# Graph layer pair on one core: first pass in 512-column panels, four of ten row groups turned in 32x32 blocks on VectorE

## The chip, the core and the metric

The kernel runs on one core of a Trainium2 chip. The metric is the device time of one execution in microseconds (us), taken as the median of several runs. One further execution was recorded by the hardware profiler; all rows below come from it. Engines are named as in the profile: PE (TensorE; PEld is its weight load), DVE (VectorE), ACT (ScalarE), POOL (GpSimd), SP (SyncE, which here issues transfers). Times in rows are us from the start of the span unless marked ns.

## The reference, cut to what matters

`x` is 5120 x 64, `adj` is 5120 x 5120 (105 MB in float32, on DRAM).

```python
u = par_u[0]*par_u[1] * (diag_u[:, None] * ego_u @ W_u) + ego_u     # rows 0..2047 of x
i = par_i[0]*par_i[1] * (diag_i[:, None] * ego_i @ W_i) + ego_i     # the other rows
e = jnp.concatenate([u, i], axis=0)
h = adj @ (adj.T @ e)                                               # both products read adj
out = layernorm(h) * ln_gamma + ln_beta + x
x = layernorm(x + out)
u_comm = adj @ (x @ B.T) - jnp.sum(adj, axis=1, keepdims=True) * (x @ B.T)
x = layernorm(x + tanh([x, t] @ W1 + b1) @ W2 + b2 + u_comm)
```

## The kernel before, in words

The first pass makes h and reads adj once. It goes over panels of W = 256 columns of adj (NB = 20 blocks J). A panel is loaded as ten row groups of G = 4 times 128 rows (`raw`, ten slots, one per group; L267 to L277, rows of 1 KB into 128 partitions, 512 KB a load). For a column block, y = adj[:, block].T @ e is summed over all 40 row tiles, and then adj[:, block] @ y is added into h. The second product contracts over columns, so it wants the panel transposed.

PE does, per block and group: eight 128x128 transposes of raw into PSUM (`turn_tiles`, L673 to L683), the product of raw with E into the yT bank (`mm_y`, L685 to L693; four float32 products of 256 columns, two instructions each), and, one block behind, the product of the transposed tiles AT with y (`mm_h`, L702 to L714). Once per block it turns yT into y (`turn_y`, L695 to L700). ACT copies the turned tiles from PSUM into AT (L334, 128x1024 a copy) and yT from PSUM (L323). DVE copies y (L524) and adds each mm_h result into hT (L530). `block_products` (L716) writes out PE's order: turn group g, [at g = 0 turn y], E product of g, AT product of g + 1. The block J = 0 is peeled (L727 to L740): it interleaves the making of E (`mm_e`, L665; `turn_xs`, L654) with turning and the E products. A loop runs J = 1 to 19. SP reloads a raw slot as soon as the E product of that group is done (wait on `p1_done`, L276).

The tail takes the last AT products inside `ROUNDS` of layer norms and small products (L793 to L805; `centre_h` L751 first). The second pass then reads adj again, in pieces of 32-partition quarters (`load_quarter`, L216; rows of 2560 bytes), which DVE turns in 32x32 blocks (L640), and PE multiplies them (L844). SP loads the quarters 0 and 1 of a piece (partitions 0 to 63), ACT the quarters 2 and 3; ACT issues its first ones only after the rounds. Its buffer `raw2` lies where the first pass's buffers were, so `wait_slot` (L219) holds the first four pieces back: by the progress of E products for n = 0 and 1, of AT products for n = 2 and 3.

Of the kernel before, what the change touches and what calls it, by code (L numbers as in the profile page):

```python
# [29 lines left out]
P = 128  # L30
# [8 lines left out]
W = 256  # L39
# [4 lines left out]
RAW = NG  # L44
HN = G * P // 2

# [25 lines left out]
BANK_YT, BANK_Y = 0, 1  # L72
BANK_T = 2
BANK_P2 = 6
# [11 lines left out]
def build(nc, x, adj, W_u, diag_u, par_u, W_i, diag_i, par_i, ln_gamma, ln_beta, t, B, W1, b1, W2, b2, out):  # L86
    ctx = ExitStack()
    with ctx:
# [37 lines left out]
        yT = sb("yT", [P, W])  # L126
        y = sb("y", [P, CH, D])
# [5 lines left out]
        with ExitStack() as first:  # L133

            raw = sb("raw", [P, RAW, G, W], scope=first)
            AT = sb("AT", [P, NG, CH, G * P], scope=first)
            E = sb("E", [P, T, D], scope=first)

# [7 lines left out]
        with ExitStack() as second:  # L146
            raw2 = sb("raw2", [P, SLOTS, RB, QW], scope=second)
            tt = sb("tt", [P, TBUF, TJ, ROWS2], scope=second)

            Z = sb("Z", [P, T, D], scope=second)  # L150
            Zm = sb("Zm", [P, SETS, D], scope=second)
            xS = sb("xS", [D, SETS, Q, BLK], scope=second)
            a = sb("a", [P, 2, G, D], scope=second)
            sq = sb("sq", [P, 2, G, D + 1], scope=second)
            sums = sb("sums", [P, G], scope=second)
            sqsum = sb("sqsum", [P, 2, G], scope=second)
            rstd = sb("rstd", [P, 2, G], scope=second)
            x1 = sb("x1", [P, 2, G, D], scope=second)

            ot = sb("ot", [P, G2, OC], scope=second)  # L160
            oz = sb("oz", [P, G2, D], scope=second)
            o = sb("o", [P, G2, D], scope=second)
            osq = sb("osq", [P, G2, D], scope=second)
            ovar = sb("ovar", [P, 3, G2], scope=second)
            eps_t = sb("eps_t", [P, G2], scope=second)
# [12 lines left out]
        hT_zeroed, scratch_zeroed = sem("hT_zeroed"), sem("scratch_zeroed")  # L178
        t_done, at_ready = sem("t_done"), sem("at_ready")
        p1_done, yT_copied, y_turned = sem("p1_done"), sem("yT_copied"), sem("y_turned")  # L180
# [24 lines left out]
        out_v = out.rearrange("(t p) d -> p t d", p=P)  # L205
        x_v = x.rearrange("(t p) d -> p t d", p=P)
# [11 lines left out]

        def wait_slot(eng, n):  # L219

            if n >= SLOTS:
                eng.wait_ge(tt_made, TPP * (n - SLOTS + 1))
            else:
                free = p1_done if n < SLOTS // 2 else p2_done
                eng.wait_ge(free, 2 * (NG * (NB - 1) + (n % 2 + 1) * NG // 2))
# [22 lines left out]
        def _(sp):  # L248
# [18 lines left out]
            def load_block(J, peeled):  # L267
                first_col = J * W if peeled else sp.snap(J * W)
                for g in range(NG):
                    if peeled and 1 <= g < len(X_PARTS):  # L270
                        load_x(g)
                    if peeled and g == NG // 2:
                        load_consts()
                    s = g % RAW
                    if not peeled:
                        sp.wait_ge(p1_done, 2 * (NG * (J - 1) + g + 1))  # L276
                    sp.dma_start(raw[:, s, :, :], adj_cols[:, g, :, bass.ds(first_col, W)]).then_inc(raw_in[s], 16)  # L277

# [6 lines left out]
            with sp.Fori(1, NB) as J:  # L285
                load_block(J, False)

# [16 lines left out]
        def _(act):  # L304
# [15 lines left out]
            def copy_yT(J):  # L320

                act.wait_ge(p1_done, 2 * NG * J)
                act.copy(yT[:, :], ps[:, BANK_YT, 0:W]).then_inc(yT_copied, 1)  # L323

            def keep_tiles(J, peeled):
                for g in range(NG):
                    if peeled and g + 2 < NG:
                        copy_xsT(g + 2)
                    n = NG * J + g
                    act.wait_ge(t_done, n + 1)  # L330
                    if not peeled:
                        act.wait_ge(p2_done, 2 * (NG * (J - 1) + g + 1))
                    b0 = BANK_T + g % 2 * CH
                    act.copy(AT[:, g, :, :], ps[:, b0:b0 + CH, :]).then_inc(at_ready, 1)  # L334

# [3 lines left out]
            with act.Fori(1, NB) as J:  # L339
                copy_yT(J)  # L340
                keep_tiles(J, False)
            copy_yT(NB)


# [146 lines left out]
        def _(dve):  # L491
# [28 lines left out]
            def make_y(J):  # L520

                dve.wait_ge(y_turned, J)
                yv = ps[:, BANK_Y, 0:CH * D].rearrange("p (k d) -> p k d", d=D)
                dve.tensor_copy(y[:, :, :], yv).then_inc(y_ready, 1)  # L524
# [18 lines left out]
            for g in range(NG - 1):  # L543
                make_e(g + 1)
                if g == NG // 2:
                    make_consts()
                if g + 3 < NG:
                    scale_x(g + 3)
                if g + 2 == NG:
                    dve.wait_ge(e_made, NG)  # L550
                    dve.memset(hT[:, 0:SCRATCH], 0.0).then_inc(scratch_zeroed, 1)
# [12 lines left out]
            dve.tensor_copy(out_sel[:, D:OC], add_halves[:, D - 1:D]).then_inc(sel_made, 1)  # L564
            dve.wait_ge(hT_zeroed, 1)
            dve.wait_ge(scratch_zeroed, 1)

            def block_work(J):
                make_y(J)
                for g in range(NG):  # L570
                    add_h(J, g)

            with dve.Fori(1, NB) as J:
                block_work(J)
            make_y(NB)
# [53 lines left out]
            for n in range(PIECES * NG2):  # L629
                slot = n % SLOTS  # L630
                dve.wait_ge(raw2_sp[slot], 32 * (n // SLOTS + 1))
                dve.wait_ge(raw2_act[slot], 32 * (n // SLOTS + 1))
                if n == 0:
                    dve.wait_ge(p1_done, 2 * NG * NB)
                for h in range(TPP):
                    v = n * TPP + h
                    if v >= TBUF:
                        dve.wait_ge(tt_read, 2 * (v - TBUF + 1))
                    blocks = raw2[:, slot, :, h * TJ * BLK:(h + 1) * TJ * BLK].rearrange("p b (j c) -> p j b c", c=BLK)
                    dve.transpose(tt[:, v % TBUF, :, :].rearrange("p j (b r) -> p j b r", r=BLK), blocks).then_inc(tt_made, 1)  # L640
# [3 lines left out]
        def _(pe):  # L644
# [28 lines left out]
            def turn_tiles(J, g, peeled):  # L673

                n = NG * J + g
                pe.wait_ge(raw_in[g], 16 * (J + 1))
                if not peeled or g >= 2:
                    pe.wait_ge(at_ready, n - 1)
                for k in range(CH):
                    for r in range(G):  # L680
                        ins = pe.transpose(ps[:, BANK_T + g % 2 * CH + k, r * P:(r + 1) * P],  # L681
                                           raw[:, g, r, k * P:(k + 1) * P], ident[:, :])
                ins.then_inc(t_done, 1)  # L683

            def mm_y(g):  # L685

                for r in range(G):
                    i = g * G + r
                    half = r % 2 * D
                    ins = pe.matmul(ps[half:half + D, BANK_YT, 0:W], E[:, i, :], raw[:, g, r, :],  # L690
                                    start=(i < 2), stop=(i >= T - 2))
                    if r >= G - 2:
                        ins.then_inc(p1_done, 1)  # L693

            def turn_y(J):  # L695
                pe.wait_ge(yT_copied, J)
                for k in range(CH):
                    ins = pe.matmul(ps[:, BANK_Y, k * D:(k + 1) * D], yT[:, k * P:(k + 1) * P], add_halves[:, :],  # L698
                                    start=True, stop=True)
                ins.then_inc(y_turned, 1)  # L700

            def mm_h(J, g):  # L702
# [3 lines left out]
                pe.wait_ge(at_ready, NG * (J - 1) + g + 1)  # L706
                if g >= 2:
                    pe.wait_ge(h_added, NG * (J - 1) + g - 1)
                for c in range(2):
                    for k in range(CH):  # L710
                        ins = pe.matmul(ps[k * D:(k + 1) * D, BANK_P2 + g % 2, c * HN:(c + 1) * HN], y[:, k, :],  # L711
                                        AT[:, g, k, c * HN:(c + 1) * HN], start=True, stop=True)
                        if c:
                            ins.then_inc(p2_done, 1)  # L714

            def block_products(J):  # L716
                for g in range(NG):
                    turn_tiles(J, g, False)
                    if g == 0:
                        turn_y(J)  # L720
                    mm_y(g)
                    if g == 0:
                        mm_h(J, 0)
                    if g + 1 < NG:
                        mm_h(J, g + 1)

            for g in range(NG):  # L727
                if g == 0:
                    turn_tiles(0, 0, True)
                if g + 1 < NG:  # L730
                    mm_e(g + 1)
                if g:
                    turn_tiles(0, g, True)
                pe.wait_ge(e_made, g + 1)
                mm_y(g)
# [13 lines left out]
            def centre_h(g):  # L749

                pe.wait_ge(h_added, NG * (NB - 1) + g + 1)  # L751
                if g >= 2:
                    pe.wait_ge(h_scaled, g - 1)
                elif g == 0:
                    pe.wait_ge(at_ready, NB * NG)
# [76 lines left out]
            pe.wait_ge(h_added, NG * NB)  # L832
# [41 lines left out]
```

## Time and profile before

| what | value |
|---|---|
| three runs | 1048.80, 1058.79, 1061.53 us; median 1058.79 |
| the profiled execution | 1060.78 us, of which the span (first to last instruction) is 1059.0 |
| busy share of the span | PE 87%, DVE 38%, ACT 26%, POOL 9% |
| HBM read | 211.26 MB, 201 GB/s over the span |

How to read it: the slices divide the span into 40 equal parts and give the busy share in tenths. The chain of waits follows the last instruction back to what released it. A row of the stretch table gives, for one stretch, the busy time and count of each engine, PE's granted clock (1.00 is 2.4 GHz, 0.50 is 1.2 GHz), the mean busy share of the 16 DMA engines and what they moved. Busy times of pipelined matmuls overlap, so durations in sequence are read from the chain of waits, and rates from starts.

### The profile page before, as it was taken

The numbers are of one execution on the slowest core, as the hardware profiler recorded it, in microseconds if no ns is written. First come the engines' busy times: TensorE is split into PE (matmuls) and PEld (weight loads), VectorE is DVE, ScalarE is ACT, GpSimd is POOL, SyncE is SP. The second block draws the span as 40 slices with busy tenths as digits, with TensorE's granted clock in tenths as the row PEclk, the third lists the DMA queues.
The fourth block names the chain that finished last, engine by engine and source line by source line (L and its number), as shares of the span: only waits on it lengthen the run. The fifth ranks groups of instructions, "written<-read, shape, count | busy, mean of one in ns | idle before, by whom it ended". The sixth has DMA issues, their size and how long they took to land.

```text
span 1059.0 us, 17760 instructions
## 1 busy us (share of the span) xinstructions
PE 917.1 (87%) x7062; PEld 614.6 (58%) x7062; DVE 407.3 (38%) x416; ACT 270.3 (26%) x422; POOL 99.7 (9%) x182
## 2 busy tenths in 40 slices
PE   6889999999999999999999999997766666566665
PEld 4566666666666666666666667784434344343443
DVE  1122222222222222222222237358665465565664
ACT  1333333333333333333333334410000000000000
POOL 3210000000000000000000016301101101101012
PEclk9999999999999999999999999869988888888877
DMA  8545565555555556555555352499999999999991
GB/s 226 153 139 179 179 186 172 178 178 178 178 178 178 179 178 188 171 178 178 178 178 177 116 100 51 86 238 323 318 318 295 284 260 289 284 287 289 296 277 26
DMA packets 161457, 213.01 MB, mean 201 GB/s; under 512 B 17964, under 2 KB 120468, under 8 KB 161428
## 3 DMA queue, kind: packets, MB, share of 16 engines
q1 hardware_dynamic: 139312, 160.11, 52.3%
q10 hardware_dynamic: 22116, 52.49, 18.0%
q8 instruction: 21, 0.34, 0.1%
q14 instruction: 8, 0.07, 0.0%
HBM read 211.26 MB, written 1.31 MB: 201 GB/s over the span
## 4 chain that ended last, share of the span: by engine, by line
PE 67%; DMA 25%; DVE 3%; SPq 2%; issue 1%; ACT 1%; POOL 1%; ACTq 0%; POOLq 0%; DVEq 0%
DMA raw<-in_adj_dram 25%; PE ps L681 20%; PE ps L690 19%; PE ps L711 16%; PE ps L844 3%; DVE tt L640 2%; PE ps L813 2%; SPq L217 2%; PE ps L665 1%; PE ps L789 1%; PE ps L776 1%; PE ps L781 1%; PE ps L698 1%; PE ps L654 1%; PE ps L758 1%
## 5 line engine op out<-in xcount | busy, mean ns | idle before, releaser
L844 PE MATMUL ps<-tt,Zm 128*64 128x256 f32 x1600 | 223.6, 441 | 114.4 <-DVE tt L640 113.1
L334 ACT COPY AT<-ps 128x1024 f32<-128x1024 f32 x200 | 202.7, 1013 | 365.8 <-PE ps L681 306.5
L530 DVE TENSOR_TENSOR hT<-hT,ps 128x512 f32<-128x512 f32 x200 | 137.5, 687 | 373.2 <-PE ps L711 373.2
L640 DVE STREAM_TRANSPOSE tt<-raw 128x2560 f32<-128x2560 f32 x80 | 222.5, 2822 | 139.4 <-DMA raw<-in_adj_dram 122.4
L844 PEld LDWEIGHTS ps<-tt,Zm 128*64 128x64 f32 x1600 | 137.5, 159 | 194.1 <-issue 112.3
L681 PE MATMUL ps<-ident,raw 128*128 128x128 f32 x1600 | 221.1, 282 | 2.0 <-DVE out_sel L564 2.0
L690 PE MATMUL ps<-raw,E 128*64 128x256 f32 x1600 | 220.4, 397 | 0.0
L681 PEld LDWEIGHTS ps<-ident,raw 128*128 128x128 f32 x1600 | 173.6, 142 | 75.8 <-issue 75.2
L711 PE MATMUL ps<-AT,y 128*64 128x256 f32 x1600 | 204.1, 380 | 0.4 <-DVE y L524 0.4
L711 PEld LDWEIGHTS ps<-AT,y 128*64 128x64 f32 x1600 | 114.5, 138 | 58.0 <-issue 0.7
L690 PEld LDWEIGHTS ps<-raw,E 128*64 128x64 f32 x1600 | 98.2, 138 | 61.5 <-issue 31.8
L401 ACT COPY ot<-ps 128x130 f32<-128x130 f32 x20 | 5.4, 268 | 204.3 <-PE ps L822 204.3
L439 POOL MEMSET sq<- 128x520 f32 x1 | 0.5, 531 | 564.6 <-PE ps L690 564.6
L471 POOL TENSOR_TENSOR oz<-Z,ot 128x128 f32<-128x128 f32 x20 | 8.0, 402 | 308.7 <-ACT ot L401 308.7
L397 ACT COPY accT<-ps 128x256 f32<-128x256 f32 x20 | 7.4, 372 | 92.0 <-PE ps L844 92.0
L524 DVE COPY y<-ps 128x128 f32<-128x128 f32 x20 | 5.9, 293 | 54.0 <-PE ps L698 54.0
L445 POOL TENSOR_TENSOR rstd<-sqsum,minus_half 128x4 f32<-128x4 f32 x20 | 20.0, 1012 | 14.8 <-DVE sqsum L578 14.8
L513 DVE SCALAR_TENSOR_TENSOR E<-ps,pp,X 128x256 f32<-128x256 f32 x10 | 4.8, 484 | 39.5 <-PE ps L665 39.5
L406 ACT ACTIVATE osq<-o 128x64 f32<-128x64 f32 x40 | 9.9, 248 | 31.2 <-POOL o L478 31.2
L813 PE MATMUL ps<-BTc,xS 64*128 64x64 f32 x80 | 17.3, 418 | 0.0
L813 PEld LDWEIGHTS ps<-BTc,xS 64*128 64x128 f32 x80 | 17.1, 330 | 0.1
L318 ACT COPY hT<-ps 64x512 f32<-64x512 f32 x10 | 5.8, 579 | 40.5 <-PE ps L654 40.5
(77 smaller groups left out, 336.7 us busy)
## 6 DMA issues: line engine op xcount, KB each, us to landing
raw<-in_adj_dram SPq DMA_DIRECT2D x200, 512.0 KB, 3.5
raw<-in_adj_dram SPq DMA_DIRECT2D x80, 640.0 KB, 24.0
raw<-in_adj_dram ACTq DMA_DIRECT2D x80, 640.0 KB, 16.8
out_dram<-X SPq DMA_DIRECT2D x20, 64.0 KB, 26.2
X<-in_x_dram SPq DMA_DIRECT2D x1, 512.0 KB, 7.5
X<-in_x_dram SPq DMA_DIRECT2D x1, 384.0 KB, 8.8
X<-in_x_dram SPq DMA_DIRECT2D x1, 256.0 KB, 6.6
X<-in_x_dram SPq DMA_DIRECT2D x1, 128.0 KB, 2.3
```

Source lines behind the costliest of these rows:

```text
L217: eng.dma_start(raw2[q * BLK:(q + 1) * BLK, n % SLOTS, :, :], quarter(n, q)).then_inc(landed, 16)
L334: act.copy(AT[:, g, :, :], ps[:, b0:b0 + CH, :]).then_inc(at_ready, 1)
L445: pool.tensor_tensor(rstd[:, ln, :], sqsum[:, ln, :], minus_half[:, :], ALU.pow).then_inc(ready, 1)
L530: dve.tensor_tensor(cols, cols, ps[:, BANK_P2 + g % 2, :], ALU.add).then_inc(h_added, 1)
L640: dve.transpose(tt[:, v % TBUF, :, :].rearrange("p j (b r) -> p j b r", r=BLK), blocks).then_inc(tt_made, 1)
L654: ins = pe.transpose(ps[0:D, BANK_XST, r * P:(r + 1) * P], xs[:, g % 2, r, :], ident[:, :])
L665: ins = pe.matmul(ps[:, BANK_E, r * D:(r + 1) * D], xsT[:, r * P:(r + 1) * P], w[:, :], start=True, stop=True)
L681: ins = pe.transpose(ps[:, BANK_T + g % 2 * CH + k, r * P:(r + 1) * P], raw[:, g, r, k * P:(k + 1) * P], ident[:, :])
L690: ins = pe.matmul(ps[half:half + D, BANK_YT, 0:W], E[:, i, :], raw[:, g, r, :], start=(i < 2), stop=(i >= T - 2))
L711: ins = pe.matmul(ps[k * D:(k + 1) * D, BANK_P2 + g % 2, c * HN:(c + 1) * HN], y[:, k, :], AT[:, g, k, c * HN:(c + 1) * HN], start=True, s ...
L813: ins = pe.matmul(ps[:, BANK_ZM + b % 2, i * D:(i + 1) * D], xS[:, b * ZB + i, :, :].rearrange("k q c -> k (q c)"), BTc[:, :], start=True, ...
L844: ins = pe.matmul(acc(m)[half:half + D, :], Zm[:, k, :], tt[:, v % TBUF, i, :], start=(k < 2), stop=(k >= SETS - 2))
```

## The change

A panel has 512 columns (ten blocks, nine in the loop). Row groups 0, 3, 6 and 9 are no longer turned on PE: their panel is loaded a second time, by fourths of 128 columns, each fourth into 32 partitions of `rawq` (four slots, each half of a group's 512 rows; rows of 512 bytes, 128 KB a load), and DVE turns it in 32x32 blocks into VT. SP issues fourths 0 and 1, ACT 2 and 3. Since VT's rows are in another order than AT's, y is made in two orders (yT and y get a second index). mm_h now sums four column chunks in PSUM, so DVE adds into h ten times per 512 columns, where it was twenty. PE's order within a group becomes: turn g (six groups), AT product of g, E product of g. ACT copies y where DVE did. `raw` has five slots of 512 columns. In the second pass the first piece is held back until the AT products of the tail have begun, the third and fourth until the ninth of them. The diff, cut:

```diff
-W = 256
+W = 512
-RAW = NG
+RAW = NG // 2
+TURN_AT = {0: 2, 3: 5, 6: 8, 9: 9}
+PGROUPS = [g for g in range(NG) if g not in TURN_AT]
+HALVES = 2
+RQ = 4
+QC = W // 4
+RB1 = G * P // HALVES // 32
...
+        adj_v = adj.rearrange("(m b r) c -> r m b c", b=RB1, r=BLK)
+        def load_vgroup(eng, J, first_col, v, quarters, landed):
+            for h in range(HALVES):
+                u = HALVES * v + h
+                slot = u % RQ
+                if not (isinstance(J, int) and HALVES * NV * J + u < RQ):
+                    eng.wait_ge(vt_made, HALVES * NV * J + u - RQ + 1)
+                for q in quarters:
+                    src = adj_v[:, VGROUPS[v] * HALVES + h, :, bass.ds(first_col + q * QC, QC)]
+                    eng.dma_start(rawq[q * BLK:(q + 1) * BLK, slot, :, :], src).then_inc(landed[slot], 16)
...
-                free = p1_done if n < SLOTS // 2 else p2_done
-                eng.wait_ge(free, 2 * (NG * (NB - 1) + (n % 2 + 1) * NG // 2))
+                if n == 0:
+                    eng.wait_ge(vt_made, HALVES * NV * NB)
+                eng.wait_ge(p2_done, 2 * (NG * (NB - 1) + (2, 5, 9, 9)[n]))
...
# SP, load_block(J), per group g
-                        sp.wait_ge(p1_done, 2 * (NG * (J - 1) + g + 1))
+                        sp.wait_ge(p1_done, 2 * (NG * J + g - RAW + 1))
                     sp.dma_start(raw[:, s, :, :], adj_cols[:, g, :, bass.ds(first_col, W)]).then_inc(raw_in[s], 16)
+                    if not peeled and g == 1:
+                        load_vgroup(sp, J - 1, sp.snap((J - 1) * W), NV - 1, (0, 1), rawq_sp)
+                    if g >= RAW and g - RAW < NV - 1:
+                        load_vgroup(sp, J, first_col, g - RAW, (0, 1), rawq_sp)
...
# ACT, per block
+                if not peeled:
+                    load_vgroup(act, J, first_col, 0, (2, 3), rawq_act)
+                    copy_yT(J)
+                    copy_y(J)
                 for g in range(NG):
...
+                    if g in PGROUPS:
+                        if not peeled:
+                            act.wait_ge(p2_done, 2 * (NG * (J - 1) + g + 1))
+                        for u in range(2):
+                            act.wait_ge(t_done, 2 * n + u + 1)
+                            b0 = BANK_T + 2 * u
+                            act.copy(AT[:, PGROUPS.index(g), 2 * u:2 * u + 2, :],
+                                     ps[:, b0:b0 + 2, :]).then_inc(at_ready, 1)
+                    if g == 0:
+                        load_vgroup(act, J, first_col, 1, (2, 3), rawq_act)
+                    if g == 4:
+                        load_vgroup(act, J, first_col, 2, (2, 3), rawq_act)
+                    if g == 6:
+                        load_vgroup(act, J, first_col, 3, (2, 3), rawq_act)
...
# DVE
+            def turn_vgroup(J, v):
+                for h in range(HALVES):
+                    u = HALVES * v + h
+                    vgroup_in(dve, J, u, rawq_sp)
+                    vgroup_in(dve, J, u, rawq_act)
+                    blocks = rawq[:, u % RQ, :, :].rearrange("p b (j c) -> p j b c", c=BLK)
+                    rows = slice(h * RB1 * BLK, (h + 1) * RB1 * BLK)
+                    dve.transpose(VT[:, v, :, rows].rearrange("p j (b r) -> p j b r", r=BLK), blocks).then_inc(vt_made, 1)
             def block_work(J):
-                make_y(J)
                 for g in range(NG):
                     add_h(J, g)
+                    for v in range(NV):
+                        if TURN_AT[VGROUPS[v]] == g:
+                            turn_vgroup(J, v)
...
# PE
             def turn_y(J):
-                pe.wait_ge(yT_copied, J)
+                pe.wait_ge(at_ready, 2 * NP * J)
+                for v in range(2):
+                    pe.wait_ge(yT_copied, 3 * J + 2 * v - 2)
...
             def block_products(J):
                 for g in range(NG):
-                    turn_tiles(J, g, False)
+                    if g in PGROUPS:
+                        turn_tiles(J, g, False)
                     if g == 0:
                         turn_y(J)
-                    mm_y(g)
-                    if g == 0:
-                        mm_h(J, 0)
-                    if g + 1 < NG:
-                        mm_h(J, g + 1)
+                    if 0 < g < NG - 1:
+                        mm_h(J, g)
+                    mm_y(J, g)
+                    if g in (0, NG - 1):
+                        mm_h(J, g)
```

## Rows read from the trace of the kernel before

**Rows 1.** Page, busy tenths and rates in 40 slices of the span

```profile
PE   6889999999999999999999999997766666566665
...
DMA  8545565555555556555555352499999999999991
GB/s 226 153 139 179 179 186 172 178 178 178 178 178 178 179 178 188 171 178 178 178 178 177 116 100 51 86 238 323 318 318 295 284 260 289 284 287 289 296 277 26
```

**Rows 2.** Stretch table, the loop of the first pass (header names its columns)

```profile
core 0: us, PE busy (x) PEld busy (x) DVE busy (x) ACT busy (x) POOL busy (x), PEclk, DMA share, GB/s
...
64.10:622.70 558.60, 558.55 (x4623) 373.58 (x4624) 135.74 (x209) 197.61 (x207) 0.00 (x0) 1.00 0.56 172
```

**Rows 3.** Chain of waits, one block of the loop: start, us, what

```profile
301.04 1.02 PE ps L681 x8
302.06 0.39 PE ps L698 x4
...
303.47 1.73 PE ps L711 x16
305.19 1.02 PE ps L681 x8
306.22 1.01 PE ps L690 x8
307.23 0.86 PE ps L711 x8
...
330.44 0.59 PE ps L681 x4
```

**Rows 4.** Groups by line, whole span: busy us, mean ns, idle before

```profile
L640 DVE STREAM_TRANSPOSE tt<-raw 128x2560 f32<-128x2560 f32 x80 | 222.5, 2822 | 139.4 <-DMA raw<-in_adj_dram 122.4 <-issue 11.3 <-PE ps L844 5.8
...
L334 ACT COPY AT<-ps 128x1024 f32<-128x1024 f32 x200 | 202.7, 1013 | 365.8 <-PE ps L681 306.5 <-PE ps L711 59.4
...
L530 DVE TENSOR_TENSOR hT<-hT,ps 128x512 f32<-128x512 f32 x200 | 137.5, 687 | 373.2 <-PE ps L711 373.2
...
L323 ACT COPY yT<-ps 128x256 f32<-128x256 f32 x20 | 7.5, 373 | 0.0
```

**Rows 5.** Timeline, ACT's first load issues of the second pass

```profile
682.70 5.53 ACTq L217 DMA_DIRECT2D raw<-in_adj_dram  x8
```

**Rows 6.** Stretch table, three stretches; last: rates in 40 slices of 8 to 12

```profile
22.00:28.00 6.00, 5.33 (x23) 3.32 (x23) 0.82 (x2) 1.08 (x2) 1.45 (x2) 1.00 1.07 355
...
686.00:699.00 13.00, 13.00 (x63) 13.00 (x63) 5.62 (x3) 1.74 (x3) 0.00 (x0) 0.50 1.06 199
740.00:760.00 20.00, 15.64 (x122) 10.28 (x121) 13.56 (x5) 1.23 (x6) 2.59 (x6) 0.91 1.05 315
...
GB/s 364 318 292 294 264 279 271 284 294 287 305 313 294 246 243 264 271 276 328 348 338 379 348 328 348 358 320 300 302 312 289 287 287 271 261 241 230 220 218 220
```

**Rows 7.** Chain of waits, the peeled block and the loop's first group

```profile
27.56 1.97 PE ps L665 x8
29.52 1.90 PE ps L681 x8
...
34.99 1.10 PE ps L665 x8
36.09 1.02 PE ps L681 x8
...
39.36 1.10 PE ps L665 x8
...
64.15 1.12 PE ps L681 x8
```

**Rows 8.** Timeline of PE, last E product and first centring products

```profile
623.35 1.08 PE L690 MATMUL ps<-raw,E 128*64 128x256 f32 x8
...
627.88 1.16 PE L758 MATMUL ps<-centre,hT 128*128 128x128 f32 x8
...
633.51 1.16 PE L758 MATMUL ps<-centre,hT 128*128 128x128 f32 x8 [1.35 <-DVE hT L530]
```

## What I predict, and how it is worked out

> **What bounds the kernel now.** I read the slices of the page first, because the change touches only one pass. PE is at 9 tenths from slice 4 to slice 23, while DMA shows about 5 tenths and 178 GB/s [rows 1]. So in the first pass the transfers have room. The stretch table confirms it: in 64.10 to 622.70 PE is busy 558.55 of 558.60 us at clock 1.00 (the 2.4 GHz level), with DVE at 135.74, ACT at 197.61 and the DMA share at 0.56 [rows 2]. That stretch is the block loop with its 19 passes; one takes 29.40 us (301.04 to 330.44 [rows 3]). The chain of waits inside one block is PE alone: per row group 1.02 us for eight transposes, 1.01 for the product with E, 0.865 for the product with AT, and once per block 0.39 for turning y [rows 3]. Ten groups make 28.95 + 0.39 = 29.34 us. After 682.70 the second pass is bound by transfers; the change leaves its loops alone.
>
> **The change part by part.** The sum is made against the profiled execution (span 1059.0, 1060.78 us; the median of the three runs shown is 1058.79, 0.2% less).
>
> *Per 512 columns on PE.* Before: two blocks, 58.8 us. Removed: four of ten groups are no longer turned on PE, so 96 transposes stay of 160; at 1.02/8 = 0.1275 us they cost 12.24 us instead of 20.40. Kept: as many products with E and AT as before (16 instructions for each group and product, 256 columns wide). Sixteen instructions of the AT product in a row took 1.73 us [rows 3], so 17.3 for ten groups. For the E product the trace has only runs of eight at 1.01; sixteen cost between 2 x 0.865 + 0.15 = 1.88 (the 0.15 by which eight exceed the AT product paid once) and 2 x 1.01 = 2.02, so 18.8 to 20.2. Added: y is turned in two orders, sixteen instructions instead of eight per 512 columns, 4 x 0.39 = 1.56. Sum 49.9 to 51.3; I take 50.6, nearer to the run of sixteen that the trace shows.
>
> *Who hides what else is new.* DVE: eight block transposes of 1024 elements per partition; 2560 elements take 2.82 us [rows 4], so 1.13 each, 9.0 per block, and ten additions into h at 0.687 [rows 4] instead of twenty: 15.9 us of DVE in 50.6. They stand between additions on an in-order engine: each pair delays the next addition by 2.2 us, and the product that needs it comes two groups later, some 7 us. ACT: twelve copies of 1.01 (as before), the three yT copies and the y copy (about 1.9 us by the 0.37 for 256 columns [rows 4]), and 16 load issues; eight took 5.53 us when issued back to back [rows 5], so 0.7 each, 11 us. Sum 25 us of 50.6. The one place where they stand in the way is the end of a block: ACT issues the next block's first four loads ahead of the yT copies, and each pair waits until DVE has turned the half that frees its slot. By the durations above, group 8's AT product ends 5.5 us before the block's end, its addition and the second half's turn 3.0 us later, the issues at about 0.5 us before the end; then the yT copy takes 0.6. PE turns y at the end of the block, behind the AT product of group 9, and so waits about 0.3 us. Each block: 50.9 us. If an issue cost 1.2 us in the loop, it would wait 2 us more.
>
> *Transfers.* Per block 10.49 MB in 2 KB rows into 128 partitions, and newly 4.19 MB in 512-byte rows into 32 partitions each: 14.68 MB. The trace shows 1 KB rows into 128 partitions at 355 GB/s when they were queued, 256-byte rows of X at 218 to 220 in the lowest slices, and rows of 2560 bytes into 32-partition quarters at 199 when only the two upper quarters moved, at 315 when both halves did [rows 6]. So the raw loads need 10.49/0.355 = 29.6 us; the quarters at best 4.19/0.315 = 13.3 and, one side at a time behind the raw loads, 4.19/0.199 = 21.1. Together 42.9 to 50.7 us per block, just under PE's 50.9; I take the cover as holding, since ACT's half of the quarters moves beside SP's raw loads. Lead times are long: raw has five slots, so a group is loaded five groups (25 us) ahead; a turned group's quarters are issued 2 to 6 groups before DVE wants them (12 us for the first). The Trainium skill (DMA: Bandwidth & Descriptors, section Bandwidth) lists 138 GB/s for a transfer of 64 KB and 341 for 1 MB; a quarter here is 128 KB. By that figure the quarters would take an estimated 30.4 us and the block 60.0, and the whole gain would be gone. No row of before has a transfer of that size in a loop; eight 640 KB quarters queued together moved at 199 [rows 6].
>
> *First block.* The loop starts at 64.15 now. In the peeled block one group takes 7.43 us before 34.99 and 4.37 after (27.56 to 34.99, 34.99 to 39.36), because the same eight transposes take 1.90 and then 1.02 [rows 7]. With 512 columns ten E products are added, three at 1.9 and seven at 1.0: 12.7 us; transposes change by -1.9, +1.9, +1.9 in the slow part and by 4 - 3 = +1 times 1.02 in the fast: 2.9 us. Since group 2 then falls half into the faster part, about 3 us come back. Loop start 77, from 70 (faster part reached earlier) to 85 (the first 1 MB panel, queued behind x, lands late).
>
> *Loop.* From 64.15 to 624.43 [rows 7, 8] are 560.3 us, 1.7 more than 19 passes of 29.40: the loop loses that once. Nine passes after: 9 x 50.9 + 1.7 = 459.8, to 537.
>
> *Tail.* From the last E product to the first centring product took 627.88 - 624.43 = 3.5 us [rows 8]. After: y turned in 1.56, its copy about 0.95, two AT products 3.7: 6.3 us from the loop's end, rounded to 6.5. Then the rounds: 54.8 us (627.88 to the first loads of ACT at 682.70). Each AT product in them is 0.87 longer. In the first three rounds PE waits for DVE (1.35 us at 633.51 [rows 8]), which hides it; in five of the rounds it is on the path, +4.5. SP's half of the second pass's first loads is now issued in the rounds instead of from 610 on; the fourth is released with round 6, some 25 us before the rounds end, and two of 1.31 MB at 199 GB/s need 13: hidden. From ACT's first load to the end is as before: 1059.0 - 682.7 = 376.3.
>
> Sum: 77 + 459.8 + 6.5 + 59.3 + 376.3 = 978.9 span, plus 1.8 around it = 981 us, 7.5% less.
>
> **The rivals.**
> 1. *In-order waits* (0.14). ACT's loads ahead of the yT copies, or DVE waiting for quarters between additions, hold PE for 2 to 4 us per block. For it: SP and ACT both wait for slots in program order; against it: the slack worked out above. 9 x 2 to 4 gives 999 to 1017; the yT copy starting late and PE pausing at the turn of y would show it.
> 2. *Transfers become the bound, moderately* (0.14). The quarters share the engines with the raw loads so that block time is 54 to 60: at the DMA busy time of 1 KB rows in the steady state (172 GB/s at share 0.56, so 307 GB/s [rows 2]) the raw loads take 34.2, with 21.1 for the quarters 55.3 us, so 981 + 9 x 4.4 = 1021. Up to 57.2 it is still faster by over 2%, beyond that within 2%.
> 3. *Transfers become the bound and the kernel slower* (0.10). A 512-byte row may cost an engine as much as a 1 KB row does (16 x 1024 B / 355 GB/s = 46 ns), stretched on one side as 2560-byte rows are (355/199): 82 ns; 8192 rows on 16 engines are 42 us, with the raw loads 71.6 us per block, so 981 + 9 x 20.7 = 1167. For it: the stretch on one side is in the trace; against it: 256-byte rows moved at 219 GB/s, 19 ns each, so a small row does cost less. It decides where the block passes 50.9 + 79.8/9 = 59.8 us, that is where the quarters move at less than 4.19/30.2 = 139 GB/s; slower by over 2% is below some 130. The figure of the Trainium skill given above stands at this point.
> 4. *It doesn't do what it says*: the transposes leave PE, but it only waits in their place. Then the block stays at 58.8 and the time is 981 + 71 = 1052; it is the upper end of rival 2 and has its chance there.
>
> **How the numbers follow.** PE stays the bound: 0.62, with 965 to 995 from its own bounds (block 49.9 to 51.6, loop start 70 to 85). Rival 1 lies wholly below 1037.6, which is 2% under the median (about what a measurement of this kernel can tell from no change); rival 2 has 0.06 there and 0.08 within 2%; rival 3 has 0.10 above. Faster 0.62 + 0.14 + 0.06 = 0.82, same 0.08, slower 0.10. The range 960 to 1030 holds the first case, rival 1 and the lower half of rival 2, some 0.8 in all.
>
> **What would show it.** Right: in the loop PE still at 9 tenths and clock 1.00; ten blocks with a period of 50 to 52 us; 960 transposes of raw on PE where 1600 were; DMA share near 0.85 to 0.95 at some 285 GB/s; 80 new DVE transposes of 1.1 us whose wait for transfers is small; loop start at 70 to 85 and loop end near 537. Wrong would be PE waiting in the loop, with the raw loads as releaser (rivals 2 and 3), or with ACT's yT copy or DVE's turned groups as releaser (rival 1); a DMA share over 1.0 throughout the loop at less than 260 GB/s would be rival 3. The prediction fails also if sixteen E products cost more than 2.02, or if the rounds lose more than their 4.5 us.

## The result, and the profile after

The changed kernel takes 1014.75 us (median of 4 runs, 1006.56 to 1018.39); the kernel before, run beside it, 1054.13 (4 runs). The ratio is 0.961 with an interval of 0.952 to 0.970: faster, 33.8 us above the predicted 981 and inside the range. The forecast was 7.5% less, and 3.9% came. The profiled execution is the fastest of the four, 1006.56 us (span 1004.8). The one profile of before, 1060.78 us, is of an execution near the slow end of that kernel's own runs (1048.80 to 1061.53), so a difference of some 10 us in a stage that the change left alone is not read as its effect. Divided as in the prediction:

| term, us | predicted | measured | difference |
|---|---|---|---|
| start of the loop | 77 | 75.8 | -1.2 |
| loop, nine blocks | 459.8 (50.9 each) | 497.0 (55.2 each) | +37.2 |
| loop end to ACT's first load of the second pass | 65.8 | 65.4 | -0.4 |
| second pass | 376.3 | 366.6 | -9.7 |
| span | 978.9 | 1004.8 | +25.9 |

The stretch table of the changed kernel shows the three stretches of this table (columns as in [rows 2]):

```profile
75.80:572.80 497.00, 455.16 (x3889) 321.82 (x3889) 144.77 (x161) 119.55 (x144) 0.67 (x3) 0.97 1.09 259
572.80:638.20 65.40, 63.77 (x468) 45.87 (x468) 39.13 (x92) 27.19 (x67) 28.42 (x30) 1.00 0.42 82
638.20:1004.80 366.60, 252.54 (x1768) 164.98 (x1768) 222.92 (x81) 28.03 (x126) 51.80 (x120) 0.84 0.98 276
```

In the loop PE was busy all the time [rows 2]; now it is idle for 41.8 of 497.0 us, and the DMA share went from 0.56 to 1.09. The page's slices say the same (compare [rows 1]):

```profile
PE   6789997989899798989899899996766675566665
...
DMA  8999999999999999999999555599999999999991
GB/s 255 261 274 249 270 277 253 279 235 288 241 284 255 276 267 269 276 248 281 228 284 236 127 105 106 113 275 343 329 315 284 314 268 299 269 292 290 299 307 31
```

The DMA engines are marked busy for the whole first pass and move some 260 GB/s. Where the second pass had the same full share, slices 28 to 30 moved 315 to 343. That is a first sign that the transfers are now the bound, and slower than they can be; the experiments test it.

Who waits for them is in the waits of the loop's undisturbed middle, 125 to 510 (engine, line, what it waits for: us in total, times, longest):

```profile
DVE VT L598 <- DMA rawq<-in_adj_dram: 84.2, 36, 9.5
...
PE ps L763 <- DMA raw<-in_adj_dram: 30.6, 13, 3.6
```

PE's only long wait is for the raw panel, which goes into 128 partitions as before, now in rows of 2 KB where they had 1 KB. Its transfers take long too. The stretch, and the issues in it (count, size, median us from issue to landing):

```profile
125.00:510.00 385.00, 351.28 (x2990) 248.88 (x2988) 110.67 (x123) 91.06 (x110) 0.00 (x0) 0.96 1.11 265
...
raw<-in_adj_dram SPq DMA_DIRECT2D x69, 1024.0 KB, 16.2
rawq<-in_adj_dram SPq DMA_DIRECT2D x112, 128.0 KB, 11.3
rawq<-in_adj_dram ACTq DMA_DIRECT2D x110, 128.0 KB, 10.5
```

What PE would do if nothing were late is seen in the chain of waits where it runs through PE alone, around the turn of a block:

```profile
405.78 1.93 PE ps L789 x16
407.71 1.88 PE ps L778 x16
409.59 1.73 PE ps L807 x16
411.31 1.90 PE ps L763 x16
413.21 1.88 PE ps L807 x16
415.09 1.73 PE ps L778 x16
```

L789 turns y, L778 is the E product, L807 the AT product, L763 the transposes. Six groups with transposes (1.90 + 1.88 + 1.73), four without (1.73 + 1.73), 1.93 for turning y and 0.15 once for the product behind it give 49.0 us. The block took 55.2, so 6.2 us of it are waiting and what waiting brings with it: 41.8/9 = 4.6 idle, and 1.6 of slower work. PE's timeline shows that second part (idle time before in brackets):

```profile
332.11 1.96 PE L763 MATMUL ps<-ident,raw 128*128 128x128 f32 x16 [3.03 <-DMA raw<-in_adj_dram]
...
340.20 2.69 PE L763 MATMUL ps<-ident,raw 128*128 128x128 f32 x16 [2.53 <-DMA raw<-in_adj_dram]
342.82 2.84 PE L807 MATMUL ps<-AT,y 128*64 128x256 f32 x16
```

After the second of two waits the same sixteen transposes take 2.69 instead of 1.90, and the product 2.84 instead of 1.88. The granted clock is 0.86 on the mean of 334 to 346, so it stood at the lower level (0.50) for a part of it, and 0.97 over the loop where it was 1.00. These waits cost more than their length.

### The profile page after: what moved, and what is told of

Its sections match the earlier page's. It is cut to its first block, busy times and chain, and to the rows that moved or that the text cites. A ratio compares the mean times of both kernels' runs of the same rounds, so it can differ in the third digit from the quotient of the medians.

```text
span 1004.8 us, 16539 instructions
## 1 busy us (share of the span) xinstructions
PE 826.1 (82%) x6502; PEld 572.6 (57%) x6502; DVE 426.0 (42%) x377; ACT 194.0 (19%) x362; POOL 99.7 (10%) x182
## 4 chain that ended last, share of the span: by engine, by line
DMA 46%; PE 23%; SPq 22%; DVE 5%; issue 3%; ACT 1%; POOL 1%; ACTq 0%; POOLq 0%; DVEq 0%
DMA raw<-in_adj_dram 27%; DMA rawq<-in_adj_dram 19%; SPq L249 9%; SPq L317 6%; PE ps L807 5%; PE ps L778 5%; SPq L237 5%; PE ps L763 3%; PE ps L939 3%; DVE tt L720 2%; PE ps L908 2%; DVE VT L598 2%; PE ps L884 1%; PE ps L871 1%; PE ps L876 1%
## 5 line engine op out<-in xcount | busy, mean ns | idle before, releaser
L778 PE MATMUL ps<-raw,E 128*64 128x256 f32 x1600 | 190.8, 383 | 0.0
L395 ACT COPY AT<-ps 128x1024 f32<-128x1024 f32 x120 | 115.6, 1015 | 342.5 <-PE ps L807 342.1
L604 DVE TENSOR_TENSOR hT<-hT,ps 128x512 f32<-128x512 f32 x100 | 67.2, 678 | 251.3 <-PE ps L807 251.1
L763 PE MATMUL ps<-ident,raw 128*128 128x128 f32 x960 | 128.9, 292 | 38.0 <-DMA raw<-in_adj_dram 38.0
L763 PEld LDWEIGHTS ps<-ident,raw 128*128 128x128 f32 x960 | 113.8, 150 | 60.3 <-issue 54.8
L778 PEld LDWEIGHTS ps<-raw,E 128*64 128x64 f32 x1600 | 113.9, 138 | 58.1 <-issue 2.5
L598 DVE STREAM_TRANSPOSE VT<-rawq 128x1024 f32<-128x1024 f32 x80 | 97.6, 1235 | 113.5 <-DMA rawq<-in_adj_dram 113.3
L807 PE MATMUL ps<-AT,y 128*64 128x256 f32 x960 | 121.1, 396 | 3.8 <-DVE hT L604 3.8
L807 PEld LDWEIGHTS ps<-AT,y 128*64 128x64 f32 x960 | 65.8, 141 | 42.9 <-issue 12.4
L807 PE MATMUL ps<-VT,y 128*64 128x256 f32 x640 | 76.1, 380 | 0.7 <-ACT y L377 0.7
L807 PEld LDWEIGHTS ps<-VT,y 128*64 128x64 f32 x640 | 45.6, 137 | 23.6 <-ACT y L377 0.8
L789 PEld LDWEIGHTS ps<-add_halves,yT 128*128 128x128 f32 x160 | 18.6, 191 | 5.5 <-ACT yT L371 4.8
L789 PE MATMUL ps<-add_halves,yT 128*128 128x64 f32 x160 | 20.0, 278 | 1.9 <-DVE out_sel L642 1.9
## 6 DMA issues: line engine op xcount, KB each, us to landing
raw<-in_adj_dram SPq DMA_DIRECT2D x100, 1024.0 KB, 15.7
```

Source lines behind the costliest of these rows:

```text
L395: act.copy(AT[:, PGROUPS.index(g), 2 * u:2 * u + 2, :], ps[:, b0:b0 + 2, :]).then_inc(at_ready, 1)
L598: dve.transpose(VT[:, v, :, rows].rearrange("p j (b r) -> p j b r", r=BLK), blocks).then_inc(vt_made, 1)
L604: dve.tensor_tensor(cols, cols, ps[:, BANK_P2 + g % 2, :], ALU.add).then_inc(h_added, 1)
L763: ins = pe.transpose(ps[:, BANK_T + k, r * P:(r + 1) * P], raw[:, g % RAW, r, k * P:(k + 1) * P], ident[:, :])
L778: ins = pe.matmul(ps[half * D:(half + 1) * D, BANK_YT + c, 0:WC], E[:, i, :], raw[:, g % RAW, r + half, c * WC:(c + 1) * WC], start=(i < 2 ...
L789: ins = pe.matmul(ps[:, BANK_Y, (v * CH + k) * D:(v * CH + k + 1) * D], yT[:, v, k * P:(k + 1) * P], add_halves[:, :], start=True, stop=True)
```

## The experiments

Theories after the result: *sides*: a quarter that goes into 32 partitions loads one half of the partitions only (0 to 63 or 64 to 127) and is slow itself, and the raw load beside it is held up by the slow half; *rows*: rows of 512 bytes cost too much each; *order* (T2): the raw loads stand behind SP's quarters, which wait for slots, so they start late; and that loads of 128 KB are too small or too many. In the recorded expectations T1 says that the transfers themselves are too slow, S is *sides*, B stands for bytes and number of loads alone, C for 32 partitions per load, whichever they are. The measure is the block's period in the loop, of which PE's own work is 49.0. A median stands with its range; a time without a range is one execution, and so is every period, from the profile. The kernel before ran beside each group of kernels on their chip: 1056.11 (7 runs) beside *without the bytes*, *order*, *longer rows* and the first *sides of each queue*; 1052.89 (7 runs) beside *the changed kernel once more*, *both halves*, *three groups* and *three groups with mixed sides*; 1051.01 (11 runs) beside *all on one half* and the second run each of *sides* and *three groups*.

**Without the bytes.** The quarters load one of their eight row blocks, so the turned groups hold old data after the first use of each slot.

```diff
+                    nb = RB1 if isinstance(J, int) and HALVES * NV * J + u < RQ else 1
-                    src = adj_v[:, VGROUPS[v] * HALVES + h, :, bass.ds(first_col + q * QC, QC)]
+                    src = adj_v[:, VGROUPS[v] * HALVES + h, 0:nb, bass.ds(first_col + q * QC, QC)]
...
```

> Left out: after the first use of each slot a quarter loads only one of its eight row blocks (512 KB per block of columns in place of 4.19 MB), so the turned tiles hold old data. Both theories (T1: the 16 DMA engines need 55 us for a block's 14.68 MB; T2: SP's in-order queue holds the raw loads of groups 7 and 8 behind quarters and slot waits) let PE be the bound here: PE's own 48.8 us and little more, so a period of 49 to 50.5 in the loop and some 50 us less than the changed kernel, about 955 to 965. If the period stays above 53, both fall and the wait lies elsewhere (DVE's turns, ACT's copies). The DMA share tells what 2 KB rows cost alone: 89 ns a row if they move as fast as 1 KB rows did before.

Measured: 959.24 us, the period 48.9. The stretch 125 to 510:

```profile
125.00:510.00 385.00, 385.00 (x3402) 272.72 (x3400) 125.03 (x141) 103.69 (x125) 0.00 (x0) 1.00 0.68 220
```

PE is busy for all of it, at clock 1.00. Every wait, every issue and every DVE and ACT instruction of the change is still there; only seven eighths of the quarters' bytes and rows are gone. So the loss is the transfers', and in-order waits (rival 1) cost nothing by themselves.

**Order alone.** SP's quarters of group 6 are issued behind the raw load of group 9.

```diff
-                    if g >= RAW and g - RAW < NV - 1:
-                        load_vgroup(sp, J, first_col, g - RAW, (0, 1), rawq_sp)
+                    if g in (RAW, RAW + 1, NG - 1):
+                        load_vgroup(sp, J, first_col, min(g - RAW, NV - 2), (0, 1), rawq_sp)
```

> Nothing left out: SP issues its quarters of group 6 after the raw load of group 9, no longer between those of groups 7 and 8. T2: the raw loads of groups 8 and 9 start earlier, PE's waits for them go, period 51 to 52, time 980 to 990. T1: the same bytes in another order, period 55 and time 1005 to 1020.

Measured: 1006.32 us (999.22 to 1023.14), ratio 0.957 (0.944 to 0.970), the period 55.5. PE's waits in 125 to 510:

```profile
PE ps L763 <- DMA raw<-in_adj_dram: 19.3, 7, 3.8
PE ps L763 <- ACT AT L395: 7.4, 6, 2.2
PE ps L789 <- ACT yT L368: 6.5, 4, 2.4
```

The time is that of the changed kernel within its interval. The waits for raw fell from 30.6 to 19.3 us, but 13.9 us of waits for ACT's copies came in their place, so this edit moved the wait and did not take it. By itself it speaks against *order* only for the one group that it moved; the runs below in which the order stays and the wait goes say more.

**Longer rows.** The same bytes and sides, as four row blocks of 256 columns, rows of 1 KB instead of 512 bytes (quarters 0 and 1 then read the same block, and so do 2 and 3; what is turned is not the group's panel).

```diff
+                    src = adj_v[:, VGROUPS[v] * HALVES + h, 0:RB1 // 2, bass.ds(first_col + q // 2 * 2 * QC, 2 * QC)]
+                    dst = rawq[q * BLK:(q + 1) * BLK, slot, :, :].rearrange("p (b w) c -> p b (w c)", w=2)
...
```

> Changed data: a quarter loads half as many rows of 1 KB each, the same bytes, so the turned tiles hold other columns. T1 with the number of small rows as the price: 4096 rows fewer per block at some 27 to 38 ns on 16 engines are 7 to 10 us less of engine time against the saved bytes' share of nothing, so the period falls to 50 to 52 and the time to some 970 to 980. T1 with one-sidedness or the bytes alone as the price: period 54 to 56. T2: 55.

Measured: 1007.78 us, the period 54.9. The stretch 125 to 510:

```profile
125.00:510.00 385.00, 350.73 (x3003) 248.33 (x3004) 113.04 (x126) 91.85 (x109) 0.00 (x0) 0.97 1.07 265
```

265 GB/s as before the edit. Half as many rows gain nothing: *rows* falls, and with it that part of rival 3 which was a price for each small row.

**The sides of each queue.** SP takes the quarters 0 and 2 of a group, ACT 1 and 3, so that each queue goes to both halves in turn. Bytes, rows, counts and order stay.

```diff
-                        load_vgroup(sp, J, first_col, g - RAW, (0, 1), rawq_sp)
+                        load_vgroup(sp, J, first_col, g - RAW, (0, 2), rawq_sp)
...
-                    load_vgroup(act, J, first_col, 0, (2, 3), rawq_act)
+                    load_vgroup(act, J, first_col, 0, (1, 3), rawq_act)
```

> Nothing left out: SP loads the fourths 0 and 2, ACT 1 and 3, so each queue alternates between the lower and the upper 64 partitions. T1 with one-sided quarters as the reason for the low rate: the period falls by up to 3 us, the time to about 985 to 1000. T1 with the 512-byte rows as the reason, or with the sum of bytes alone: no change, within 1% of the changed kernel (1005 to 1020). T2: no change.

Measured: 990.05 us (969.61 to 1009.00), the period 52.3. These runs scattered (the profiled one took 985.09), so the same kernel ran again later:

> The kernel with mixed sides once more, because its first four runs spread from 970 to 1009. Theory S: a period of 51 to 53.5, between PE's 48.9 and the changed kernel's 54 to 55; time 985 to 1000. If the period is 54 or more, the first reading was chance.

Measured: 984.27 us (974.64 to 999.31), the period 51.7. The stretch 125 to 510 of this run:

```profile
125.00:510.00 385.00, 367.12 (x3211) 259.77 (x3210) 117.92 (x133) 97.66 (x118) 0.00 (x0) 0.99 1.07 284
```

284 GB/s (281 in the first profile) instead of 265 (271 in the profile below) from nothing but which queue issues which quarter. Seven of the eight runs lie below every run of the changed kernel (1006.56 to 1026.18). PE's waits for raw fell from 30.6 to 15.8 us, though a raw load still landed only after 15.7. About half of the block's excess over PE's 49.0 is gone, not all.

**The changed kernel once more**, on the chip of *both halves* and the first runs of *three groups*.

> The changed kernel itself, beside the others of this call. Nine passes of the loop at 55.2 us, 1005 to 1020 us. If its loop takes under 53 here, the chip and not the edits set the differences, and the readings of sides and groups fall.

Measured: 1016.33 us (1010.29 to 1026.18), ratio 0.964 (0.955 to 0.973), the period 54.2. The stretch 125 to 510:

```profile
125.00:510.00 385.00, 360.80 (x3106) 254.40 (x3104) 116.81 (x130) 96.16 (x118) 0.00 (x0) 0.98 1.11 271
```

So 54.2 to 55.2 is the changed kernel's block in its two profiles.

**Both halves in every load.** Each quarter's 256 rows go to all 128 partitions, two to each, instead of 32 with eight each. As many loads, as many rows of 512 bytes, as many bytes. It turns the panels in an order that the product cannot use, so this is a measurement and no layout to keep.

```diff
-        adj_v = adj.rearrange("(m b r) c -> r m b c", b=RB1, r=BLK)
+        adj_w = adj.rearrange("(m w p) c -> p m w c", w=2, p=P)
...
-                    src = adj_v[:, VGROUPS[v] * HALVES + h, :, bass.ds(first_col + q * QC, QC)]
+                    src = adj_w[:, VGROUPS[v] * HALVES + h, :, bass.ds(first_col + q * QC, QC)]
-                    eng.dma_start(rawq[q * BLK:(q + 1) * BLK, slot, :, :], src).then_inc(landed[slot], 16)
+                    eng.dma_start(rawq[:, slot, 2 * q:2 * q + 2, :], src).then_inc(landed[slot], 16)
```

> Changed data: each fourth's 256 rows of 512 bytes go to all 128 partitions, two rows each, in place of eight each to 32 partitions; the same number of loads, rows and bytes, so the turned tiles hold other values. Theory S (a load into 32 partitions uses half of what 128 partitions use, and two in a row of one queue use the same half): the block falls to PE's 48.9 to 50.5 us, the time to 958 to 975. Theory B (bytes and the number of loads alone): 55, 1005.

Measured: 949.88 us, below the expected 958 to 975; the period 48.9, PE's own. The stretch 125 to 510, then the issues in it:

```profile
125.00:510.00 385.00, 384.84 (x3402) 272.00 (x3400) 123.68 (x141) 103.78 (x124) 0.00 (x0) 1.00 0.93 293
```

```profile
raw<-in_adj_dram SPq DMA_DIRECT2D x75, 1024.0 KB, 5.9
rawq<-in_adj_dram SPq DMA_DIRECT2D x128, 128.0 KB, 5.1
rawq<-in_adj_dram ACTq DMA_DIRECT2D x123, 128.0 KB, 5.0
```

The engines are busy less (0.93, not 1.11) and move more (293, not 265 GB/s). The raw load, which this edit leaves alone, lands in 5.9 us where it took 16.2. Size and number of the loads, rows and queue order are what they were; only the partitions differ, and with them the order in which a load takes its 256 rows. The two queues in the same stretch (packets, MB, time of their packets as a share of 16 engines; q1 is SP's, with raw and quarters, q10 ACT's, with quarters alone), the changed kernel first, then this run:

```profile
q1 hardware_dynamic: 66583, 87.38, 91.7%
q10 hardware_dynamic: 30462, 14.69, 18.8%
...
q1 hardware_dynamic: 74893, 96.38, 77.1%
q10 hardware_dynamic: 34039, 16.41, 15.5%
```

One MB took 0.188 x 16 x 385/14.69 = 79 us of an engine's time in ACT's queue and 65 in SP's; with the quarters spread it took 58 and 49. So the slow quarters are only a part of the loss: SP's queue, which carries mostly raw, slows by nearly as much.

**All on one half.** The other way: ACT's quarters 2 and 3 go to partitions 0 to 63 of a second buffer that nothing reads, so half of each turned group is old data.

```diff
+                    if q < 2 or (isinstance(J, int) and HALVES * NV * J + u < RQ):
+                        dst = rawq[q * BLK:(q + 1) * BLK, slot, :, :]
+                    else:
+                        dst = rawq2[(q - 2) * BLK:(q - 1) * BLK, slot, :, :]
...
```

> Changed place: after the first use of each slot, ACT's fourths 2 and 3 go to partitions 0 to 63 of a second buffer that nothing reads, so DVE turns old data in the upper half; loads, rows and bytes are the same, and all of them now land in the lower 64 partitions. Theory S (the side decides): the block grows beyond the 54 to 55 us of the changed kernel, to 57 to 63, the time to 1025 to 1085. Theory C (32 partitions per load as such, whichever they are): unchanged, 54 to 56 us and 1005 to 1020.

Measured: 1048.09 us, the period 59.6; the changed kernel did not run on this chip. The first and the last turn of y in PE's timeline, nine blocks apart ((611.46 - 74.71)/9 = 59.6), then the stretch:

```profile
74.71 2.00 PE L795 MATMUL ps<-add_halves,yT 128*128 128x64 f32 x16 [1.94 <-DVE out_sel L648]
...
611.46 2.00 PE L795 MATMUL ps<-add_halves,yT 128*128 128x64 f32 x16
```

```profile
125.00:510.00 385.00, 332.06 (x2768) 235.74 (x2766) 102.21 (x115) 85.28 (x104) 0.00 (x0) 0.94 1.01 246
```

Same bytes again, 246 GB/s. A load goes into 32 partitions in both kernels, so their number alone does not set the rate; which half they lie in counts. The series by where the quarters land is now: one half 59.6, each queue its half 54.2 to 55.2, each queue both halves in turn 51.7 to 52.3, all partitions 48.9 (where PE is the bound, so the transfers need less).

**Three turned groups instead of four.** If transfers are the bound at 55.2 and PE at 49.0, the change has gone too far by one group. Groups 0, 4 and 9 are turned on DVE, with six half-group slots; PE gets 1.90 us more and a quarter of the second loads goes. Slots and turned groups change together, so the run shows what the whole is worth and not each part.

```diff
-TURN_AT = {0: 2, 3: 5, 6: 8, 9: 9}
+TURN_AT = {0: 2, 4: 6, 9: 9}
-RQ = 4
+RQ = 6
...
-                    eng.wait_ge(vt_made, HALVES * NV * J + u - RQ + 1)
+                    eng.wait_ge(vt_made, HALVES * NV * J + (u - RQ + 1 if v < NV - 1 else 1))
...
-                    if g == 6:
-                        load_vgroup(act, J, first_col, 3, (2, 3), rawq_act)
...
+            pool.wait_ge(y_turned, NB)
```

> Nothing left out: groups 0, 4 and 9 are turned on VectorE instead of 0, 3, 6 and 9; six slots of rawq. Transfers per block 13.63 MB, at the 266 GB/s of the changed kernel 51.2 us; PE 48.9 + 1.9 = 50.8. Both theories: period 51 to 52.5, some 27 to 38 us less than the changed kernel, 970 to 985. If the wait were not one for transfers but for the order of the queues, it would stay at 54 to 56.

Measured: 974.38 us (970.04 to 987.49), ratio 0.924 (0.917 to 0.931), the period 50.95. The same kernel on another chip:

> Three groups once more, with more rounds: PE bound at 50.8 us a block, 968 to 982 us, a ratio to the kernel before of 0.92 to 0.93.

Measured: 982.06 us (973.19 to 986.21, 6 runs), ratio 0.936 (0.930 to 0.942), just outside both expected ranges. Two neighbouring turns of y in PE's timeline, and the stretch, of the second of the two runs:

```profile
126.52 2.00 PE L788 MATMUL ps<-add_halves,yT 128*128 128x64 f32 x16
177.46 2.00 PE L788 MATMUL ps<-add_halves,yT 128*128 128x64 f32 x16
```

```profile
125.00:510.00 385.00, 383.66 (x3376) 272.54 (x3372) 105.04 (x122) 113.93 (x136) 0.00 (x0) 1.00 1.10 265
```

The period is 50.94 us in most blocks (51.1 on the mean), within 0.1 of 49.0 + 1.90 = 50.9, and PE is busy for 383.66 of 385.00: PE is the bound again. This beats both kernels. But the DMA share was 1.00 in the one run and 1.10 in the other, and the raw loads landed in 7.4 and in 14.6 us, so the transfers seem to stand just behind PE.

**Three groups with mixed sides**, the two edits together.

> Nothing left out: three groups, and SP loads the fourths 0 and 2, ACT 1 and 3. Transfers at the 282 GB/s of the run with mixed sides need 48.3 us, less than PE's 50.8. Theory S: PE is the bound, period 50.8 to 51.3, time 968 to 978, 5 to 10 less than three groups with unmixed sides. Theory B: as three groups alone, period 51 to 52.5.

Measured: 980.88 us (972.98 to 986.04), ratio 0.932 (0.926 to 0.938), the period 51.1. No gain over three groups alone; the intervals overlap. The DMA share fell from 1.00 to 0.93 and the raw loads landed in 6.3 instead of 7.4 us, but PE was the bound already. I had counted on 5 to 10 us from this step, which was a gain off the critical path.

## Why the prediction was right, and where it was off

The side and the range were right, but not by the course that I trusted: PE was to stay the bound (0.62), and transfers became it (rival 2, 0.14). The time lies in the range because its upper part had been left for rival 1 and the lower half of rival 2; that the block stopped at 55.2 and went no further was luck as far as my working goes. The time was 33.8 us too low, and the profiled run's difference is mainly in one term, the loop.

- **The step that failed** is under *Transfers*: "Together 42.9 to 50.7 us per block, just under PE's 50.9; I take the cover as holding, since ACT's half of the quarters moves beside SP's raw loads." The block took 55.2 us. The sum adds two rates, each read where nothing of the other kind moved (355 GB/s for 128-partition loads, 199 to 315 for quarters among quarters [rows 6]), and has no term for what the one does to the other. No row read from before has a quarter beside a 128-partition load, and the reason that I gave for the cover is the very place where it fails. If the raw loads are put at the estimated 29.6, the quarters' price is 55.2 - 29.6 = 25.6 us, more than either end (13.3 and 21.1); all on one half it is 59.6 - 29.6 = 30.0, spread at most 48.9 - 29.6 = 19.3. Part of that price falls on the raw loads themselves: an MB in SP's queue took 65 us of an engine's time, and 49 with the quarters spread.
- **Rival 2** named what came: the block at 55.3 and 1021 us; measured 55.2 and 1014.75. It had a slower raw load (34.2) and the 21.1. That raw loads slow is borne out, but its 34.2 comes from the loop of before, where no quarter moves, so the agreement to 0.1 us is in part chance. I gave it 0.14; with a cover of 0.2 us at the worse bound that was too little.
- **Rival 3** fell by its price for each small row (longer rows: 54.9); its other factor, the stretch on one side, points the way that the runs on sides do. Its point from which the change stops paying, 59.8 us, was nearly met with all quarters on one half: 59.6 us and 1048.09 beside 1051.01. The sign kept for rival 3, "a DMA share over 1.0 throughout the loop at less than 260 GB/s", showed up with rival 2 (1.09 at 259), so that sign did not tell the two apart.
- **Rival 1** fell with the run without bytes: period 48.9, so no hold of 2 to 4 us. **Rival 4** came in part: PE's work fell from 58.8 to 49.0, and 6.2 of these 9.8 us came back as waits and what follows them.
- **The size of a load.** The Trainium skill (DMA: Bandwidth & Descriptors, section Bandwidth) lists 138 GB/s for a transfer of 64 KB. The size did not act so here: spread over all partitions, the same 128 KB loads ran beside the raw loads at 293 GB/s in all with PE as the bound. A price of 25.6 us would be 4.19/25.6 = 164 GB/s, but from another cause.
- **PE's own block** was 50.6 in the prediction and is 49.0: sixteen E products took 1.73 (I had 1.88 to 2.02), sixteen transposes 1.90 (2.04), turning y cost more, 1.93 for 1.56. It would have helped only where PE is the bound.
- **Beside it**: loop start 75.8 (77 predicted) and the tail 65.4 (65.8) held. DVE's turn of 1024 elements took 1.24 us (1.13 by scaling) and stayed hidden; ACT's issues held PE nowhere, as the run without bytes shows.
- **The second pass** ran 366.6 us here, 364.5 to 374.5 in the study's kernels, and 376.3 in the one profile of before. Its loops are the same in all, and the changed kernel itself took 374.5 in its second profile, so most of the 9.7 us may be spread between executions. Whether a part comes from its first pieces being loaded earlier was not tried.

What stays open: the trace has no record by partition or port, so that the two halves are what the loads compete for is a reading of the series, not seen directly; its two ends (59.6 and 48.9) are one execution each; and nothing run here tells why mixed sides regain half and not all. The Trainium skill (SBUF — State Buffer, section "Door 1: The DMA port swizzle") says that the partition's bit for 64 picks which one of a cluster's two ports a transfer reaches, and that a step of 32 stays on the same one, so a quarter of 32 partitions reaches half of the ports. The order of the series (59.6, 55, 52, 48.9) agrees with it; the ports themselves are shown by no run here.

## What to carry to other kernels

A second load that "fits into the idle DMA time" has to be priced beside the load that it will run with: here transfers into 32 partitions slowed the full-width load next to them (16.2 us for 1 MB, 5.9 when the same bytes were spread over all partitions), and that load is the one that PE waits for. Where work is moved from one engine to another resource, move only until the two are level: by the rate measured here (14.68 MB in 55.2 us), three groups' 13.63 MB take 51.2 us against PE's 50.9, and three groups (974 to 982 us) beat four (1015 us). To tell size, rows, order and place of a transfer apart, keep the bytes and change one of them; each was a few lines.

## What was not expected of the hardware

- A DMA share of over 1.0 says little of the rate: 246, 259, 265, 284 GB/s all stand at 1.01 to 1.11, while the fastest loop, 293 GB/s, shows 0.93.
- After two waits of PE some 11 us from end to end (3.03 and 2.53) the granted clock was 0.86 on the mean of 334 to 346, and sixteen transposes took 2.69 instead of 1.90 us.
